# Shared down products that wait chunk by chunk, a router spread over two batches, three bank pairs and twelve gather buffers

## The edit

The wait for all chunks ahead of the down products becomes a wait for one chunk at a time in the first of the four down products. The routing's steps move from chunks 1 to 10 of batch 0 to chunks 5, 7 and 9 of batch 0 and 0, 4 and 5 of batch 1, with the router's matmuls ahead of chunk 6 and the ranks' matmuls behind chunk 2 of batch 1. The last batch uses three bank pairs, its gathers twelve buffers, and its combines are placed five later among the chunks. The load back of the shared down weights is cut in two and starts ahead of the last experts' stores. A broadcast of columns by matmul with the identity becomes a transpose. The step tables of all engines are new.

```diff
 TURNS = {
     "PE": (
-        "a12 t1 a13 c2 a2 c2 a1 c2 a5 c1 a2 c1 a2 c2 a2 b2 a2 b4 a2 b1 a1 b2 a2 b1 a1 b2 a2 b4 a5 b1 a6 b1 a2 b1 a2 "
+        "a12 t1 a15 c2 a1 c4 a4 c2 a2 c1 a1 c1 a4 b2 a2 b4 a2 b1 a1 b2 a1 b1 a2 b2 a2 b4 a5 b1 a2 b1 a4 b1 a2 b2 a2 "
...
     "SP": (
-        "c1 a1 c1 a4 c1 a1 r1 s3 c1 s7 r1 s6 r1 s12 r2"
+        "a1 c2 a3 c1 a2 r1 c1 r1 s16 r1 s12 r2"
...
+NGR = 12
...
-        grow = [rows_mem[:, 512 * s:512 * (s + 1)] for s in range(4)]
+        grow = [rows_mem[:, 512 * s:512 * (s + 1)] for s in range(NGR)]
...
+        def pairs_of(b):
+            return 3 if b == EARLY else 2
+
+        def gate_bank(b, c):
+            return (4, 6, 2)[c % pairs_of(b)]
...
-            for e in range(E - 4, E):
-                store_expert(e, e % 2)
-            sp.wait_ge(y_out[0], 16 * (E // 2) + 16)
-            sp.wait_ge(y_out[1], 16 * (E // 2) + 16)
-            sp.dma_start(swd2, shared_pairs[2].rearrange("p (a j h) -> p a j h", a=2, j=FSC)).then_inc(pairs_back[1], 16)
+            early = 2 * (2 * EG + ED)
+            store_expert(E - 4, 0)
+            store_expert(E - 3, 1)
+            sp.wait_ge(dn_lo, 2 * E)
+            sp.dma_start(down_back[:, 0:early], shared_pairs[2][:, 0:early]).then_inc(pairs_back[1], 16)
+            store_expert(E - 2, 0)
+            sp.wait_ge(e_down, 2 * E)
+            sp.dma_start(down_back[:, early:], shared_pairs[2][:, early:]).then_inc(pairs_back[1], 16)
+            store_expert(E - 1, 1)
...
-                    if c >= 4:
-                        pool.wait_ge(combined, c - 3)
+                    if c >= NGR:
+                        pool.wait_ge(combined, c - NGR + 1)
...
-                    last = pe.matmul(dst[:, j * P:(j + 1) * P], col[:, j:j + 1].to_broadcast([P, P]), ident,
-                                     start=True, stop=True)
+                    last = pe.transpose(dst[:, j * P:(j + 1) * P], col[:, j:j + 1].to_broadcast([P, P]), ident)
...
             def shared_pe(b, first, swg=swg, swu=swu, swd=swd, hS=hS):
                 for c in range(FSC):
-                    if first and c == 2:
+                    if first and c == 6:
                         pe.wait_ge(rw_lo, 1)
...
-                    wait(pe, s_mul, FSC * b + c + 1)
+                    wait(pe, s_mul, FSC * b + c + 3 - pairs_of(b))
...
-                    if first and c == 8:
+                    if b == 1 and c == 2:
                         pe.wait_ge(r_mask, 1)
+                        pe.wait_ge(s_added, 2 * TPB)
...
-                wait(pe, s_h, FSC * (b + 1) + 2)
                 if first:
+                    pe.wait_ge(r_exp, 2)
+                    pe.wait_ge(r_shift, 1)
+                if b == 1:
                     pe.wait_ge(r_index, 1)
                 if isinstance(b, int) and b == EARLY:
-                    pe.wait_ge(pairs_back[1], 16)
+                    pe.wait_ge(pairs_back[1], 32)
                 for t in range(TPB):
                     wait(pe, s_added, TPB * b + t + 1)
                     for c in range(FSC):
+                        if t == 0:
+                            pe.wait_ge(s_h, FSC * b + c + 3)
...
-            steps = {1: route_shift, 2: route_probs, 4: route_top, 6: route_mask, 9: route_scan, 10: route_index}
+            steps = {(0, 5): route_shift, (0, 7): route_probs, (0, 9): route_top, (1, 0): route_mask, (1, 4): route_scan,
+                     (1, 5): route_index}
...
             for c in range(FSC):
                 shared_inner(EARLY, c, siluS2, hS2)
-                for n in range(4):
-                    combine(4 * c + n)
-            rest = (NT * TOPK - 4 * FSC) // TPB
+                for n in range(4 * c - 5, 4 * c - 1):
+                    if n >= 0:
+                        combine(n)
+            first_left = 4 * FSC - 5
+            rest = (NT * TOPK - first_left + TPB - 1) // TPB
             for t in range(TPB):
-                for n in range(rest):
-                    combine(4 * FSC + rest * t + n)
+                for n in range(first_left + rest * t, min(first_left + rest * (t + 1), NT * TOPK)):
+                    combine(n)
                 shared_add(EARLY, t)
                 dve.drain()
```

More of the change, by code:

```diff
@@ L41 @@
     "PE": (
[5 rows of a table removed]
[5 rows of a table added]
     ),
     "ACT": (
[5 rows of a table removed]
[5 rows of a table added]
     ),
     "DVE": (
[6 rows of a table removed]
[7 rows of a table added]
     ),
     "POOL": (
-        "a3 b1 a3 b1 a1 c1 a2 r2 a1 b1 a1 c1 a1 r2 b1 c1 r2 c1 r2"
+        "a3 b1 a3 b1 a1 c1 a1 r2 a1 c1 a1 b1 a1 r2 a1 c1 b1 r2 c1 r2"
     ),
     "SP": (
-        "c1 a1 c1 a4 c1 a1 r1 s3 c1 s7 r1 s6 r1 s12 r2"
+        "a1 c2 a3 c1 a2 r1 c1 r1 s16 r1 s12 r2"
     ),
@@ L278, in flamingo_block @@
         y_out = [sem(f"y_out{s}") for s in range(2)]
-        gathered = [sem(f"gathered{s}") for s in range(4)]
+        gathered = [sem(f"gathered{s}") for s in range(NGR)]
         combined = sem("combined")
@@ L425, in flamingo_block @@
         ey = [part(17408 + 1024 * s, 1024).rearrange("p (c h) -> p c h", c=2) for s in range(2)]
-        grow = [rows_mem[:, 512 * s:512 * (s + 1)] for s in range(4)]
-        hS2 = part(0, FSC * SEQ).bitcast(F16).rearrange("p (a j t) -> p a j t", a=2, j=FSC)
-        siluS2 = part(5632, 1024).rearrange("p (s c) -> p s c", s=2)
+        grow = [rows_mem[:, 512 * s:512 * (s + 1)] for s in range(NGR)]
+        hS2 = part(5632, FSC * SEQ).bitcast(F16).rearrange("p (a j t) -> p a j t", a=2, j=FSC)
+        siluS2 = part(11264, 1536).rearrange("p (s c) -> p s c", s=3)
         swg2 = rowsT_mem[:, 0:SWN].bitcast(F16).rearrange("p (a j f) -> p a j f", a=2, j=DC)
@@ L434, in flamingo_block @@
         up_back = part(19456, SWN).bitcast(F16).rearrange("p (n f) -> p n f", n=2 * DC)
-        swd2 = part(6656, SWN).bitcast(F16).rearrange("p (a j h) -> p a j h", a=2, j=FSC)
+        down_back = part(0, SWN).bitcast(F16)
+        swd2 = down_back.rearrange("p (a j h) -> p a j h", a=2, j=FSC)
         assert SWN <= (BATCH - 1) * NT * D // BATCH
         EARLY = BATCH - 1
+        def pairs_of(b):
+            return 3 if b == EARLY else 2
+        def gate_bank(b, c):
+            return (4, 6, 2)[c % pairs_of(b)]
         block = stack.enter_context(nc.Block())
@@ L660, in _ @@
                     c = T * TOPK + k
-                    if c >= 4:
-                        pool.wait_ge(combined, c - 3)
+                    if c >= NGR:
+                        pool.wait_ge(combined, c - NGR + 1)
                     pool.indirect_dma_start(
-                        out=grow[c % 4], out_offset=None, in_=expert_out,
-                        in_offset=bass.IndirectOffsetOnAxis(ap=gather_at[:, c:c + 1], axis=0)).then_inc(gathered[c % 4], 16)
+                        out=grow[c % NGR], out_offset=None, in_=expert_out,
+                        in_offset=bass.IndirectOffsetOnAxis(ap=gather_at[:, c:c + 1], axis=0)).then_inc(gathered[c % NGR], 16)
         @block.scalar
@@ L937, in shared_act @@
                     wait(act, s_gu, FSC * b + c + 1)
-                    wait(act, s_h, FSC * b + c + 1)
-                    act.activation(silu[:, c % 2, :], bank[4 + 2 * (c % 2)], ACT.Silu,
+                    wait(act, s_h, FSC * b + c + 3 - pairs_of(b))
+                    act.activation(silu[:, c % pairs_of(b), :], bank[gate_bank(b, c)], ACT.Silu,
                                    scale=1.0 / WS).then_inc(s_silu, 1)
                     wait(act, s_mul, FSC * b + c + 3)
-                    act.activation(h[:, 0, c, :], silu[:, c % 2, :], ACT.Copy).then_inc(s_hi, 1)
-                    if first and c == 1:
+                    act.activation(h[:, 0, c, :], silu[:, c % pairs_of(b), :], ACT.Copy).then_inc(s_hi, 1)
+                    if first and c == 5:
                         gate_logits()
-                    if first and c == 2:
+                    if first and c == 7:
                         act.wait_ge(r_shift, 1)
@@ L1298, in shared_pe @@
                             for j in range(DC):
-                                last = pe.matmul(bank[4 + 2 * (c % 2) + w], wt[:, wp, j, c * P:(c + 1) * P],
+                                last = pe.matmul(bank[gate_bank(b, c) + w], wt[:, wp, j, c * P:(c + 1) * P],
                                                  XRT[:, b, xp, j, :],
@@ L1719, in weights_s @@
                     dve.wait_ge(sw_hi, n + 1)
+                    if n == len(GATE_PIECES) - 2:
+                        dve.wait_ge(b_up, HC * BATCH)
                     dve.scalar_tensor_tensor(sw16[src][:, 1, c0:c0 + cn], stage[n % 3][:, 0:cn], WS,
@@ L1821, in shared_inner @@
                 wait(dve, s_silu, FSC * b + c + 1)
-                dve.scalar_tensor_tensor(silu[:, c % 2, :], bank[5 + 2 * (c % 2)][:, :], 1.0 / WS, silu[:, c % 2, :],
+                gated = silu[:, c % pairs_of(b), :]
+                dve.scalar_tensor_tensor(gated, bank[gate_bank(b, c) + 1], 1.0 / WS, gated,
```

(15 more changed lines are left out.)

## What the kernel has to compute

```python
x = w_norm * (xf * rsqrt(var + EPS))                     # T = 2048 rows of 512
probs = softmax(x @ w_router)                            # 32 experts
w_topk, sel = top_k(probs, 4)
...                                                      # rows to their expert, at most 256 for each
g = einsum('ech,ehf->ecf', buf, w_gate)
u = einsum('ech,ehf->ecf', buf, w_up)
y = einsum('ecf,efh->ech', silu(g) * u, w_down)          # F = 352
...
out = zeros((T, 512)).at[tok].add(gath * wv[:, None])    # four expert rows for each token
sh = silu(x @ sw_gate) * (x @ sw_up) @ sw_down           # shared expert, FS = 1408
sh = sigmoid(x @ w_shared_gate) * sh
return inp + out + sh
```

## Where the time went without the edit

| what | us |
|---|---|
| median of 3 runs | 1309.97 (1309.79 to 1311.89) |
| the profiled execution's own time | 1302.98 |
| its span in the trace | 1301.2 |
| TensorE matmul busy | 1133.8 (87%) |
| VectorE busy | 802.0 (62%) |
| ScalarE busy | 582.8 (45%) |
| GpSimd busy | 165.1 (13%) |

### Profiler output for the unedited kernel

One profiled execution on the slowest core, in us unless ns is written; L12 is line 12 of the kernel. 1 busy time (PEld: TensorE's weight loads), 2 busy tenths in 40 slices (PEclk: granted clock), 3 DMA queues, 4 the chain that ended last, 5 costly groups with the idle time before them and its releaser, 6 DMA issues.

```text
span 1301.2 us, 16484 instructions
## 1 busy us (share of the span) xinstructions
PE 1133.8 (87%) x6516; PEld 684.0 (53%) x6516; DVE 802.0 (62%) x1411; ACT 582.8 (45%) x871; POOL 165.1 (13%) x163
## 2 busy tenths in 40 slices
PE   3557779988897975997999998999999999999768
PEld 2335445555444442443444444777777777775323
DVE  5577877998877965252221221776777677773665
ACT  3754655766778564320120211555555555551110
POOL 0000000000000000005760000000000000001776
PEclk9579889999998987998999998999999999999989
DMA  8240140161031235923553002899999999974666
GB/s 324 73 162 1 33 146 1 49 227 48 1 126 66 67 99 131 358 92 138 210 204 66 1 1 98 241 301 288 315 320 296 297 273 282 276 217 170 202 211 201
DMA packets 181244, 215.03 MB, mean 165 GB/s; under 512 B 90800, under 2 KB 126256, under 8 KB 180656
## 3 DMA queue, kind: packets, MB, share of 16 engines
q1 hardware_dynamic: 170928, 180.43, 45.9%
q0 software_dynamic: 10240, 33.56, 7.7%
HBM read 125.62 MB, written 67.37 MB: 148 GB/s over the span
## 4 chain that ended last, share of the span: by engine, by line
PE 49%; DMA 5%; DVE 3%; POOL 2%; issue 2%; ACT 1%; DVEq 0%; POOLq 0%
PE banks L1338 20%; PE banks L1299 13%; PE banks L1350 9%; PE banks L1317 7%; DMA rows_mem<-expert_rows,small_u 4%; POOL rows_mem L663 2%; DVE X L1888 1%; PE banks L1280 0%; DVE arena L1851 0%; DVE arena L1822 0%; DVE arena L1825 0%; ACT arena L942 0%; DMA expert_rows<-arena 0%; DMA arena<-in_L_ffn_sw_down_dram 0%; ACT arena L939 0%
## 5 line engine op out<-in xcount | busy, mean ns | idle before, releaser
L1338 PE MATMUL banks<-rows_mem,arena 128*128 128x256 f16 (+1 forms) x2304 | 259.5, 274 | 6.5 <-DVE arena L1851 5.6
L1338 PEld LDWEIGHTS banks<-rows_mem,arena 128*128 128x128 f16 (+1 forms) x2304 | 235.5, 107 | 32.9 <-issue 7.1
L1299 PE MATMUL banks<-rowsT_mem,arena 128*128 128x512 f16 x924 | 205.3, 383 | 14.5 <-DVE arena L1720 14.5
L1299 PEld LDWEIGHTS banks<-rowsT_mem,arena 128*128 128x128 f16 x924 | 91.0, 99 | 126.3 <-DVE arena L1720 15.3
L663 POOL DMA_INDIRECT rows_mem<-expert_rows,small_u x64 | 71.2, 1112 | 546.6 <-DMA expert_rows<-arena 515.9
L1317 PE MATMUL banks<-arena 128*128 128x512 f16 x528 | 119.3, 390 | 23.8 <-DVE arena L1825 14.1
L1350 PE MATMUL banks<-arena 128*128 128x512 f16 (+1 forms) x576 | 129.8, 379 | 0.4 <-DVE arena L1871 0.4
L939 ACT ACTIVATE arena<-banks 128x512 f32<-128x512 f32 x44 | 26.1, 593 | 186.0 <-PE banks L1299 186.0
L1317 PEld LDWEIGHTS banks<-arena 128*128 128x128 f16 x528 | 52.4, 100 | 90.6 <-issue 16.3
L1822 DVE SCALAR_TENSOR_TENSOR arena<-banks,arena 128x512 f32<-128x512 f32 x44 | 30.4, 692 | 104.0 <-ACT arena L939 102.8
L1350 PEld LDWEIGHTS banks<-arena 128*128 128x128 f16 (+1 forms) x576 | 56.1, 98 | 61.9 <-issue 0.8
(11 more groups left out here) (200 smaller groups left out, 1579.2 us busy)
## 6 DMA issues: line engine op xcount, KB each, us to landing
dispatched_rows<-arena SPq DMA_DIRECT2D x4, 4096.0 KB, 15.3
expert_rows<-arena SPq DMA_DIRECT2D x32, 512.0 KB, 5.4
rows_mem<-in_L_ffn_w_gate_dram SPq DMA_DIRECT2D x16, 704.0 KB, 6.1
rows_mem<-in_L_ffn_w_up_dram SPq DMA_DIRECT2D x16, 704.0 KB, 7.5
arena<-in_L_ffn_w_gate_dram SPq DMA_DIRECT2D x16, 704.0 KB, 5.2
arena<-in_L_ffn_w_up_dram SPq DMA_DIRECT2D x16, 704.0 KB, 6.8
shared_pairs<-arena SPq DMA_DIRECT2D x3, 2816.0 KB, 24.0
rows_mem<-in_L_ffn_w_down_dram SPq DMA_DIRECT2D x16, 512.0 KB, 4.5
```

Of the source, the lines that this page charges most:

```text
L1299: last = pe.matmul(bank[4 + 2 * (c % 2) + w], wt[:, wp, j, c * P:(c + 1) * P], XRT[:, b, xp, j, :], start=(n == 0 and j == 0), stop=(n == ...
L1338: last = pe.matmul(bank[2 + c][0:fn, w * CAP:(w + 1) * CAP], wt[:, wp, j, f0:f0 + fn], erT[s][:, xp, j, :], start=(n == 0 and j == 0), sto ...
```

## A guess before measuring

From 516 us on TensorE was taken to set the pace, with the gathers becoming the last stage's limit. Gains of 14.8 + 1.7 + 5.5 - 2 + 12 + 5 = 37 us gave about 1273 us, range 1256 to 1289.

## Timing with the edit

Change in run time: -2.9%.

The changed kernel takes 1270.53 us (median of 4 runs, 1269.81 to 1273.11) against 1309.88 us beside it: the ratio is 0.9713, with a 95% interval of 0.9693 to 0.9733, so it is faster by 2.87%, or 37.6 us of 1309.9. (The two medians lie 39.4 us apart; what follows goes by the recorded ratios.)

The account below looks back on a forecast made before the run.

Parts of the forecast that it names:

- The pause ahead of the down products of batch 0: Batch 0: TensorE's wait for the routing's positions, 579.8 to 594.6 us, goes as the positions move to batch 1: 14.8 us gained.
- The clock: Batch 0's down products: they run without the clock lost in the pause, 28.7 for 30.3 us, 1.7 us gained.
- The waits for the last chunk: Batches 1 and 2: the first thirty matmuls of the first down product cover the wait, 5.5 us gained in both.
- Routing steps that delay batch 1: Batch 1: the moved routing steps delay chunks, set as a loss of 2 us.
- The last stage: After the experts: twelve buffers and a third bank pair let TensorE run nearly unbroken, about 12 us less than 112.
- the gathers become the limit: Last stage: 64 gathers of 1.11 us with gaps of 0.30 make about 90 us, then some 8 us to finish.
- the later start: Last stage: a slightly later start, allowed for within the 12 us gain without a size of its own.
- The interleaved layers: Before batch 0, 119 us without TensorE at work: new tables and cheaper broadcasts change which step waits, 5 us gained.

## Review

### Why the prediction came out right in its sum, with one step wrong and one term mis-sized

The kernel became faster by 37.6 us (2.87%). The largest part came from moving the routing's steps out of batch 0: with the routing alone put back in the changed kernel, it took 1286.88 us in place of 1270.53, which is 16.1 us by the ratios. The new tables and transposes alone gained the kernel before 6.8 us. The remaining 14.7 us lie between those two kernels, the one with new tables alone and the one with the routing put back, which differ in the wait chunk by chunk and in the last stage. The traces put 3.0 us of this in each of batches 1 and 2, and with the last stage alone put back the changed kernel lost 8.9. Each of the timed figures is known to some 3 to 4 us either way.

The forecast of 37 us owes its closeness in part to luck: the pause was taken 5.1 us too long and the last stage's gain 3.1 too large, and a wait of 6.2 us that was not foreseen, with 1.8 us more in the interleaved layers, made up for them.

- **The pause ahead of the down products of batch 0, forecast as 14.8 us, was 9.7.** This is the step that failed. It was read from the chain of waits, where ScalarE starts at 579.79 us on the tenth chunk and the down products at 594.61. But the chain had left TensorE: it followed VectorE through the scan of the ranks and the positions. TensorE itself had one more chunk and worked until 584.93; its own timeline gives an idle time of 9.67 us, and in the changed kernel with the routing put back 9.62.
- **What made up for it was not foreseen.** The new tables put the last batch's normalised rows behind the shared weights on ScalarE and VectorE. Batch 0 then starts 7 to 11 us earlier than in the first trace of the kernel before, but these rows are ready at most some 3 us earlier: SyncE issues their store at 515.3 to 518.9 us, where it was 518.6. A router ahead of chunk 2 then waits 6.2 us for them (measured with the routing put back); ahead of chunk 6 it does not wait for them. So the routing's new place is worth 16.1 us beside the new tables, more than the 9.7 us pause and the clock's share. In the traces batch 0 takes 113.2 us with the routing put back and 98.3 without: the pause, the rows and the clock make 17.7 us, less 4.1 of shorter waits that only the changed kernel has; 1.3 us of the difference are left without a name. With the tables alone, in the kernel before, batch 0 started 11.0 us earlier and took 4.4 us longer, with a wait of 6.5 us for the rows.
- **The clock, forecast as 1.7 us**, gave 1.85: the down products of batch 0 took 30.34 us behind the pause and take 28.49 without it. In the first 4.4 us behind the pause the granted clock was 0.61 of 2.4 GHz, and 1.00 after that; without the pause it is 1.00 from the first of these products to the last.
- **The waits for the last chunk, forecast as 5.5 us**, gave 2.5 and 3.0 in batches 1 and 2, where TensorE has no idle time left. The kernel with the new tables alone and the one with the routing put back differ ahead of the experts in this wait alone, and their batch 1 shows its price (wait for all chunks, then chunk by chunk); batch 2 took 88.47 and 85.44 us:

```profile
618.39:706.83 88.44, 85.64 (x397) 38.63 (x396) 18.22 (x26) 13.49 (x22) 39.27 (x41) 1.00 0.46 160
...
622.29:707.76 85.47, 85.47 (x398) 38.73 (x396) 18.22 (x26) 13.49 (x22) 39.29 (x41) 1.00 0.47 165
```

- **Routing steps that delay batch 1, forecast as a loss of 2 us**: batch 1 takes 85.94 us and batch 2, without routing, 85.48, of which 0.43 are the two products for the ranks. The loss did not come: VectorE is busy for 30.5 of the 85.9 us, and TensorE never waits.
- **The last stage, forecast as 12 us.** That the gathers become the limit held: with twelve buffers GpSimd waits 5.5 us in all for combines where it had waited 19.1, none longer than the usual gap of 0.30, and 64 gathers of 1.11 us and 63 such gaps fill 90 of the stage's 105.9 us. With four buffers alone put back, 10.2 us were lost, all of the stage's gain. The gain is 8.9 us by the timed runs and 6.4 by the traces (112.25 to 105.88 us). The term that was mis-sized is the later start: 90 us of gathers and 8 behind them left some 2 us for it within the forecast 100, and the first gather comes 8.1 us into the stage, where it had come at 3.3. In the trace the last store of expert rows, for which it waits, follows 2816 KB of shared weights that SyncE issued ahead of it. In the one trace with the load behind the stores the first gather came at 3.3 us and the stage took 101.2, 12.2 less than the 113.4 of the stage put back; but the timed runs of that kernel (ratio 0.9713, as the changed kernel's) don't show it, so what the late start costs in time is a trace's alone and stays open. The Trainium skill, in the page "DMA: Bandwidth & Descriptors", section "Queues, rings and completion order", says that a transfer engine consumes the descriptors of a ring in order; the store's 8.3 us from its issue to the gather, against 3.6 in the kernel before, are in keeping with that.
- **The interleaved layers, forecast as 5 us**, gave 6.8. TensorE starts batch 0 at 508.65 us in place of 516.42, chiefly since the last pieces of shared weights no longer stand in turn with the last batch's rows on ScalarE and VectorE: SyncE issued them in 14.6 us for 21.3, and TensorE's wait for the last piece fell from 14.5 to 6.4 us. That this order brings it and not the transposes was argued from the traces; no run parted the two. The transposes halve the broadcasts' rows in the trace and cut their busy time from 24.1 to 13.8 us (before, then after; busy us, mean ns | idle before):

```profile
L999 PE MATMUL banks<-tab,small 128*128 128x128 f32 x160 | 24.1, 305 | 2.6 <-DVE small L1423 2.6
```
```profile
L1012 PE MATMUL banks<-tab,small 128*128 128x128 f32 x80 | 13.8, 309 | 1.9 <-DVE small L1440 1.2 <-ACT arena L709 0.5
```

The Trainium skill, in the page "Perfetto Trace Analysis", section "Transposes", advises a transpose over a standard matmul where the operation is logically a transpose; the two rows agree.

### What to carry to other kernels

A row of the chain tells when the work on the chain went on, not when an engine stopped: for the idle time of an engine, read its own timeline. A step that must be finished before much later work (here, the routing before the scatter) can move into the next batch wherever the bottleneck engine has work in hand, and here it then also no longer met inputs that were not yet there. Where a transfer's landing takes several times its issue (here some 4 us to 1.4), give the row of transfers enough buffers that only the issue counts. A large load ahead of the store that starts their row delayed the row's start by 4.8 us here; whether that cost time, the timed runs leave open.

### What the runs showed of the hardware

A gather of 128 rows costs GpSimd 1.1 us in the mean, with four buffers or twelve, and a gap of 0.30 us where it waits for nothing else, and lands some 4 us after its start (for the last one, 0.95 us on GpSimd and 4.18 us to landing), so the 64 gathers of this kernel took 90 us at their best. The Trainium skill, in the page "Perfetto Trace Analysis", section "DMA Instruction — SWDGE (GPSIMD)", says that such a row ends when the descriptors are written and not when the data have moved; the two numbers agree.

The unchanged kernel before took from 1303.81 to 1311.89 us in its timed executions, 0.6% apart, and its two traces differ by 8.3 us in the whole, by 5.2 us in the first stage and by 2.4 us in the last. Differences of that size in these stages between two single traces say little. A batch in which TensorE sets the pace repeats more closely: batch 1 with the wait for all chunks took 88.44, 88.45 and 88.44 us in three traces, though batch 2 took 88.48, 89.78 and 88.47, the longest at a granted clock of 0.98 for 1.00.
